# Two-layer kernel: state of the first layer as 64x64 blocks in four parts of the TensorE array, gradients in units of 1/64, new order of work

### What does this kernel compute?

```python
def step(carry, inp):
    W, bb = carry
    xq_c, xk_c, xv_c = inp
    lr = jax.nn.sigmoid(jnp.einsum('bhkc,hcd->bhkd', xk_c, theta) + tb)
    eta = token_eta * (BASE_LR * lr / HD)
    Z1 = xk_c @ W + bb
    mu = Z1.mean(-1, keepdims=True)
    std = jnp.sqrt(Z1.var(-1, keepdims=True) + EPS)
    x_hat = (Z1 - mu) / std
    y = g * x_hat + be
    grad_output = y - (xv_c - xk_c)
    gxh = grad_output * g
    grad_x = (HD * gxh - gxh.sum(-1, keepdims=True) - x_hat * (gxh * x_hat).sum(-1, keepdims=True)) / (HD * std)
    dW = jnp.einsum('bhkc,bhkd->bhcd', eta * xk_c, grad_x)
    db = (eta * grad_x).sum(-2, keepdims=True)
    Wn, bn = (W - dW, bb - db)
    Zq = xq_c @ Wn + bn
    ...
    out = xq_c + g * ((Zq - mu2) / std2) + be
    return ((Wn, bn), out)
```

### Which lines change?

- The state is stored as `Wst`, with the two heads of a pair one above the other (rows 0 to 63 and 64 to 127) and no zeros. The product with it (L1154) becomes 16 matmuls of 64 rows, 64 output rows and 64 columns where it was 8 of 128 rows, 64 output rows and 128 columns. The update's product (L1232) becomes 16 of 64x64 by 64 where it was 8 of 64 rows, 128 output rows and 128 columns. Heads go to different rows of the array and to different PSUM banks, batches to different output rows.
- The two products `z` and `zq` now share two PSUM banks, and one pair of bias matmuls of 512 columns sets both, where each had its own matmul of 512 columns.
- The state's update on DVE is one instruction over 128 partitions where it was two over 64.
- The two divisions by 64 on DVE (L764, L774) are gone: gamma products and targets carry 1/64, and the centring multiplies by 64 in the same instruction (`scalar_tensor_tensor`).
- The state takes no memset, and four instructions over 128 partitions centre it where there were eight over 64. `gg` is made by ACT, not POOL.
- The order of calls within a step is new on all four engines.

```diff
-        Wbd = sb("Wbd", [P, B, NP, P])
+        Wst = sb("Wst", [P, B, NP, HD])
...
-        zb, zqb, db_, misc = quad[:, 2, :], quad[:, 3, :], bank[6], bank[7]
+        z_of = quad[:, 2:4, 0:256].rearrange("p h (a c) -> p a h c", a=4)
+        zq_of = quad[:, 2:4, 256:512].rearrange("p h (a c) -> p a h c", a=4)
...
 def squares(s):
                     act.wait_ge(CHUNK["z_ready"], s + 1)
+                    if s >= 4:
+                        act.wait_ge(CHUNK["zq_ready"], s - 3)
...
             for s in range(4 * NC + 6):
-                if s:
-                    take_u(s)
-                take_turned(s - 2), take_xk(s)
+                take_xk(s), take_turned(s - 2), squares(s), squares_q(s), take_u(s)
                 if s % 2:
                     bias_high((s - 3) // 2)
-                squares(s), squares_q(s), deviation(s)
-                if s == 0:
-                    take_u(s)
-                take_keys(s), deviation_q(s), take_att(s - 2), take_queries(s)
+                deviation(s), take_queries(s), deviation_q(s), take_att(s - 2), take_keys(s)
...
-                    dve.wait_ge(CHUNK["gx_sum"], 2 * s + 1)
-                    dve.tensor_scalar(sm[:, u, 0, :], sm[:, u, 4, :], 1.0 / HD, None, ALU.mult).then_inc(CHUNK["gx_sum"], 1)
-                    dve.wait_ge(CHUNK["gx_sum"], 2 * s + 2)
-                    dve.tensor_tensor(g3(gw[:, u, :]), g3(gx[:, u, :]), per(sm[:, u, 0, :]), ALU.subtract).then_inc(CHUNK["gx_centred"], 1)
+
+            def centre(s):
+                if s in LIVE:
+                    u = s % 4
+                    dve.wait_ge(CHUNK["gx_sum"], s + 1)
+                    dve.scalar_tensor_tensor(out=g3(gw[:, u, :]), in0=g3(gx[:, u, :]), scalar=float(HD), in1=per(sm[:, u, 4, :]), op0=ALU.mult, op1=ALU.subtract).then_inc(CHUNK["gx_centred"], 1)
...
-                    dve.tensor_reduce(sm[:, u, 6, :], g3(t1[:, u, :]), AX_X, ALU.add).then_inc(CHUNK["gx_xhat_sum"], 1)
-                    dve.wait_ge(CHUNK["gx_xhat_sum"], 2 * s + 1)
-                    dve.tensor_scalar(sm[:, u, 5, :], sm[:, u, 6, :], 1.0 / HD, None, ALU.mult).then_inc(CHUNK["gx_xhat_sum"], 1)
+                    dve.tensor_reduce(sm[:, u, 5, :], g3(t1[:, u, :]), AX_X, ALU.add).then_inc(CHUNK["gx_xhat_sum"], 1)
...
-                    for hh in range(2):
-                        r = slice(64 * hh, 64 * hh + 64)
-                        st_ = Wbd[r, 2 * g:2 * g + 2, 4 * hf:4 * hf + 4, r]
-                        last = dve.tensor_tensor(st_, st_, dwb[r, :, :].rearrange("p k (a c) -> p k a c", a=4)[:, :, :, r], ALU.subtract)
-                    last.then_inc(CHUNK["state_updated"], 1)
+                    st_ = Wst[:, 2 * g:2 * g + 2, 4 * hf:4 * hf + 4, :]
+                    dve.tensor_tensor(st_, st_, dwb[:, :, 0:256].rearrange("p k (a c) -> p k a c", a=4), ALU.subtract).then_inc(CHUNK["state_updated"], 1)
...
             for s in range(4 * NC + 6):
-                sum_squares(s), sum_squares_q(s), rdev(s)
+                centre(s - 1), sum_squares(s), sum_squares_q(s), rdev(s), xhat(s), rdev_q(s)
                 if s % 2:
                     bias_low((s - 3) // 2)
-                xhat(s), rdev_q(s), normed(s), gradient(s), sum_gx_xhat(s), update(s - 2)
+                normed(s), rate_of(s - 1), gradient(s), update(s - 2), sum_gx(s), sum_gx_xhat(s)
...
-            pool.memset(Wbd[:, :, :, :], 0.0).then_inc(zeros_ready, 1)
...
             for s in range(4 * NC + 1):
-                part(s - 1), less(s - 1), rated(s - 1), scaled(s), gx_xhat(s)
+                scaled(s), gx_xhat(s), rated(s - 1), part(s), less(s)
...
+            def bias_rows(s):
+                if s < 4 * NC + 4:
...
+                    r = slice(32 * (s % 4), 32 * (s % 4) + 4)
+                    rows = Bhl[r, :].rearrange("p (a h c) -> p h a c", a=4, h=2)
+                    for h in range(2):
+                        pe.matmul(quad[:, 2 + h, :].rearrange("p (q a c) -> p q a c", q=2, a=4), pair[r, :], rows[:, h].unsqueeze(1).broadcast_to([4, 2, 4, HD]),
+                                  start=True, stop=False, skip_group_check=True)
...
                 for a in range(4):
-                    for k in range(2):
-                        last = pe.matmul(to[64 * k:64 * k + 64, a * P:(a + 1) * P], T[:, 4 * hf + a, 2 * g + k, :], Wbd[:, 2 * g + k, 4 * hf + a, :],
-                                         start=False, stop=True, skip_group_check=True)
+                    for h in range(2):
+                        for k in range(2):
+                            heads, toks, cols = slice(64 * h, 64 * h + 64), slice(64 * k, 64 * k + 64), slice(256 * q + 64 * a, 256 * q + 64 * a + 64)
+                            last = pe.matmul(quad[toks, 2 + h, cols], T[heads, 4 * hf + a, 2 * g + k, :], Wst[heads, 2 * g + k, 4 * hf + a, :],
+                                             start=False, stop=True, skip_group_check=True)
...
                     for a in range(4):
-                        for k in range(2):
-                            r, c = slice(64 * k, 64 * k + 64), slice(a * P, (a + 1) * P)
-                            last = pe.matmul(dwb[:, k, c], XK[r, s % 4, c], gw[r, s % 4, c], start=True, stop=True, skip_group_check=True)
+                        for h in range(2):
+                            for k in range(2):
+                                toks, c = slice(64 * k, 64 * k + 64), slice(a * P + 64 * h, a * P + 64 * h + 64)
+                                last = pe.matmul(dwb[64 * h:64 * h + 64, k, 64 * a:64 * a + 64], XK[toks, s % 4, c], gw[toks, s % 4, c],
+                                                 start=True, stop=True, skip_group_check=True)
...
             for s in range(4 * NC + 6):
-                if s:
-                    target(s)
-                turn(s - 2), bias_rows(s), XK_(s), state(s)
-                if s == 0:
-                    target(s)
-                keys(s), att(s - 2), dW(s - 2), queries(s)
-                if s % 2 == 0:
-                    bias(s // 2 - 1)
+                XK_(s), bias_rows(s), state_q(s), state(s), target(s)
+                if s % 2:
+                    bias((s - 3) // 2)
+                queries(s), att(s - 2), keys(s), dW(s - 2), turn(s - 1)
```

More of the change, by code:

```diff
@@ L157, in build @@
         AT = piece(9).rearrange("p (u w) -> p u w", u=4)
-        zb, zqb, db_, misc = quad[:, 2, :], quad[:, 3, :], bank[6], bank[7]
+        z_of = quad[:, 2:4, 0:256].rearrange("p h (a c) -> p a h c", a=4)
+        zq_of = quad[:, 2:4, 256:512].rearrange("p h (a c) -> p a h c", a=4)
+        by_pair = lambda t: t.rearrange("p (a h c) -> p a h c", a=4, h=2)
+        db_, misc = bank[6], bank[7]
         dwb = quad[:, 0:2, :]
@@ L267, in build @@
             "wk_high", "wk_low", "wu_ready", "wu_high", "wu_low", "wq_high", "wq_low", "theta_scaled", "theta_ready"))
-        target_ready, bias_ready, bias_placed, bias_first_high, weights_centred, upper_centred, wog_ready = (sem(n) for n in (
-            "target_ready", "bias_ready", "bias_placed", "bias_first_high", "weights_centred", "upper_centred", "wog_ready"))
+        target_ready, bias_ready, bias_placed, bias_first_high, weights_centred, wog_ready = (sem(n) for n in (
+            "target_ready", "bias_ready", "bias_placed", "bias_first_high", "weights_centred", "wog_ready"))
         wq_turned, wq_turned_taken, out_weights, out_weights_taken = (sem(n) for n in ("wq_turned", "wq_turned_taken", "out_weights", "out_weights_taken"))
@@ L443, in _ @@
                 act.activation(xnT[:, b * S:(b + 1) * S], bank[b][:, :], ACT.Copy).then_inc(xn_turned_taken, 1)
+            act.wait_ge(gamma_loaded, 16)
+            act.activation(gg[:, :], gamB[:, :], ACT.Square, scale=HD ** -0.5).then_inc(wu_high, 1)
             act.wait_ge(wu_ready, 2)
-            act.activation(wuh[:, :], wu[:, :], ACT.Copy).then_inc(wu_high, 1)
+            act.activation(wuh[:, :], wu[:, :], ACT.Copy, scale=1.0 / HD).then_inc(wu_high, 1)
             def keys(m, n, src):
@@ L465, in squares @@
                     act.wait_ge(CHUNK["z_ready"], s + 1)
-                    act.activation(sqz[:, :], zb, ACT.Square).then_inc(CHUNK["z_squared"], 1)
+                    if s >= 4:
+                        act.wait_ge(CHUNK["zq_ready"], s - 3)
+                    act.activation(by_pair(sqz[:, :]), z_of, ACT.Square).then_inc(CHUNK["z_squared"], 1)
             def deviation(s):
@@ L501, in squares_q @@
                     act.wait_ge(CHUNK["zq_ready"], s - 3)
-                    act.activation(sq2[:, :], zqb, ACT.Square).then_inc(CHUNK["zq_squared"], 1)
+                    act.activation(by_pair(sq2[:, :]), zq_of, ACT.Square).then_inc(CHUNK["zq_squared"], 1)
             def deviation_q(s):
@@ L665, in _ @@
                 dve.tensor_tensor(by_chunk(xtl, b), bank[b][:, :].rearrange("p (i c) -> p i c", c=K), by_chunk(xth, b), ALU.subtract).then_inc(CHUNK["tokens_low"], 1)
-            dve.wait_ge(zeros_ready, 2)
             dve.wait_ge(w_mean_ready, 1)
-            for b in range(B):
```

(101 more changed lines are left out.)

### What did one profiled run look like?

The page is one execution under the profiler, slowest core; times in us unless marked ns, Lnnn a source line. Parts: engine busy times, 40 slices in busy tenths (PEclk is TensorE's granted clock), DMA queues, the critical chain, the costliest instruction groups (busy, mean ns, idle before and its releaser), DMA issues.

```text
span 1028.7 us, 16635 instructions
## 1 busy us (share of the span) xinstructions
PE 929.5 (90%) x6216; PEld 651.3 (63%) x6216; DVE 832.1 (81%) x1276; ACT 557.7 (54%) x826; POOL 626.5 (61%) x575
## 2 busy tenths in 40 slices
PE   2688899999999789779999999999999999999993
PEld 1456678778787667755565566656656666566552
DVE  7778999998998752678888888888897888878882
ACT  3334555555555436254666565657656666666560
POOL 5464666666666300195966696678668766866690
PEclk9989999999999989989999999999999999999997
DMA  8000000000000030220110122011111111121010
GB/s 223 16 1 1 2 1 1 2 1 1 2 2 2 1 82 2 82 72 6 55 59 13 52 69 70 19 42 60 62 30 53 60 45 29 60 71 34 30 41 26
DMA packets 25006, 38.13 MB, mean 37 GB/s; under 512 B 9336, under 2 KB 15500, under 8 KB 22880
## 3 DMA queue, kind: packets, MB, share of 16 engines
q1 hardware_dynamic: 23296, 34.81, 11.2%
q10 hardware_dynamic: 1632, 2.27, 0.7%
HBM read 28.29 MB, written 1.44 MB: 29 GB/s over the span
## 4 chain that ended last, share of the span: by engine, by line
PE 54%; POOL 18%; DVE 13%; issue 8%; ACT 5%; DMA 1%; SPq 1%; POOLq 0%; ACTq 0%; DVEq 0%
POOL hdl L1090 10%; PE bank L1117 9%; PE bank L1119 7%; PE bank L1118 7%; PE quad L1158 5%; PE bank L1379 5%; POOL hdh L1088 4%; PE bank L1268 3%; PE quad L1243 3%; ACT ex L626 2%; PE quad L1152 2%; PE quad L1420 2%; PE quad L1315 1%; PE bank L1208 1%; PE bank L1350 1%
## 5 line engine op out<-in xcount | busy, mean ns | idle before, releaser
L933 DVE TENSOR_REDUCE mx<-quad 128x4 f32<-128x2048 f32 x64 | 146.3, 2286 | 40.1 <-PE quad L1410 40.0
L1088 POOL CAST hdh<-xn 128x512 fp32r<-128x512 f32 x96 | 66.3, 690 | 143.7 <-ACT xn L611 143.7
L626 ACT ACTIVATE ex<-quad 128x2048 f32<-128x2048 f32 x64 | 120.6, 1884 | 50.1 <-PE quad L1420 49.9
L1090 POOL TENSOR_TENSOR hdl<-hd,hdh 128x512 fp32r<-128x512 f32 x96 | 129.7, 1351 | 7.7
L1090 POOL TENSOR_TENSOR hdl<-xn,hdh 128x512 fp32r<-128x512 f32 x96 | 128.8, 1341 | 7.7
L611 ACT ACTIVATE hd<-bank,b1c 128x512 f32<-128x512 f32 x128 | 88.1, 688 | 64.0 <-POOL hdl L1090 33.5
L1117 PE MATMUL bank<-hdh,W2h 128*128 128x512 f32 x256 | 111.3, 435 | 2.7 <-DVE hdl L943 2.7
L611 ACT ACTIVATE xn<-bank,b1c 128x512 f32<-128x512 f32 x128 | 87.9, 687 | 34.3 <-POOL hdl L1090 19.5
L1119 PE MATMUL bank<-hdl,W2h 128*128 128x512 f32 x256 | 101.0, 395 | 0.0
L1118 PE MATMUL bank<-hdh,W2l 128*128 128x512 f32 x256 | 100.7, 393 | 0.0
L1117 PE MATMUL bank<-cH,W1h 128*128 128x512 f32 x192 | 81.2, 423 | 0.7 <-DVE cL L960 0.7
(11 more groups left out here) (295 smaller groups left out, 2275.4 us busy)
## 6 DMA issues: line engine op xcount, KB each, us to landing
cwB<-gate_rows SPq DMA_DIRECT2D x16, 1024.0 KB, 4.7
kx<-kqh SPq DMA_DIRECT2D x32, 64.0 KB, 2.1
qx<-kqh SPq DMA_DIRECT2D x32, 64.0 KB, 2.1
ex<-in_L_ffn_W SPq DMA_DIRECT2D x1, 1024.0 KB, 5.4
kx<-kql SPq DMA_DIRECT2D x16, 64.0 KB, 2.1
qx<-kql SPq DMA_DIRECT2D x16, 64.0 KB, 2.1
num<-ob SPq DMA_DIRECT2D x16, 64.0 KB
rec<-rec_rows SPq DMA_DIRECT2D x32, 32.0 KB, 2.1
```

Source lines behind the costliest of these rows:

```text
L626: act.activation(ex[:, t % 2, :, :], quad[:, :, :], ACT.Exp, scale=float(AD) ** -0.5).then_inc(ROUND["exps_ready"], 1)
L933: dve.tensor_reduce(mx[:, t, :], quad[:, :, :], AX_X, ALU.max, negate=True).then_inc(ROUND["score_max"], 1)
L1088: pool.tensor_copy(hdh[:, m % RING, :], tile(n)).then_inc(ROUND["pool_split"], 1)
L1090: pool.tensor_tensor(hdl[:, m % RING, :], tile(n), hdh[:, m % RING, :], ALU.subtract).then_inc(ROUND["pool_split"], 1)
```

### What were the times without the change?

| what | value |
|---|---|
| time, median of 3 runs | 1027.67 us (1027.58 to 1029.29) |
| the profiled execution's own time | 1030.62 us |
| its span | 1028.7 us |
| busy share of the span: PE, PEld, DVE, ACT, POOL | 90%, 63%, 81%, 54%, 61% |
| before the first step of the scan | 0 to about 45 us |
| steps of the scan while the choice is mixed in | xhat (L751) at 51.67, 60.95, 70.82, 85.52, 96.70 and 105.91 us |
| steps in the middle | bias row (L1152) at 125.27, 135.88, 145.29, 153.88 and 161.29 us |
| second layer | from about 430 us to the end |

### Faster or slower?

New time over old: 0.9587, so faster.

The kernel after takes 985.25 us (median of 4 runs, 984.48 to 988.05), the kernel before beside it 1028.1 us. The ratio is 0.9587, with a 95% interval of 0.9566 to 0.9607: 42.8 us less. The profiled execution of after has a span of 985.9 us. All of the gain lies in the first layer: from the transposes with which the second layer starts (426.4 us before, 383.4 us after) to the end of the span it is 602 us in both.

The account below looks back on a forecast made before the run. It took TensorE's work on the state's blocks to bound the middle of the scan. Savings of 20 us in middle steps, 8 us in the first six and 2 us at the start, less 4 us of waits, gave 1001 us, range 972 to 1022.

Parts of the forecast that it names:

- TensorE sets the step of about 9.0 us: Middle of the scan: TensorE, busy for all of 100 us, sets the step as the sum of its own groups.
- Size of the blocks' saving: State products and update on TensorE: 0.6 us a step, plus 0.15 us for array shape, in some 26 steps: 20 us.
- 28 ns: Time of a 64-column record on TensorE, from the rates' 56 ns at halved speed: a gain of 0.4 us a step.
- one change of array shape less: TensorE in some 26 steps: one change of array shape fewer saves 0.15 us a step.
- 1.5 us a step as what all four parts could reach: State products and update on TensorE: the gain could reach 1.5 us with all four array parts at work.
- DVE loses 1.5 us a step, 8 us in the first six steps: First six steps, DVE on the chain: two divisions and half the 1.38 us update go, about 1.5 us a step.
- 2 us for the start: Start of the scan: it loses POOL's centring in halves, worth 2 us.
- 4 us for new waits between z and zq: Products z and zq, now sharing banks: new waits take back some 4 us of the gain.
- The way to the other side: TensorE's short records keep the rates' 56 ns: 2.2 us more in 28 steps, 1080 us; chance of slower 0.11.

### Why was the prediction right, and where its steps missed?

**The main cause.** The kernel is 42.8 us faster because the 64x64 blocks of the state take 1.3 us of every step off TensorE, the engine that was full, and because the change also clears what would have stopped the step next. The four corners were measured: before 1028 us; the blocks alone 1015.4 us; all the rest without the blocks 1020.3 us; both 985.25 us. Each part alone gives 12.7 and 7.8 us, both at once 42.8 us, so 22 us belong to neither by itself.

**TensorE sets the step of about 9.0 us: right.** The prediction read it from 100 us busy of 100 us. With the blocks undone and all else kept, TensorE was again busy for 100 of 100 us and the kernel took 1020.3 us. After the change the step is 7.67 us, 1.34 us less, and 1.28 us of that is what TensorE's two groups of matmuls lost.

**Size of the blocks' saving: the mechanism right, the term too small.** The prediction priced a record of 64 columns at 28 ns, which is 0.4 us a step, settled on 0.6 us and, with 0.15 us for one change of array shape less, on 20 us in all. Measured were 17 ns in the products and 19 ns in the update, about 1.3 us a step, and the 26 steps from the sixth normalization to the last are 34.5 us shorter together. The 28 ns came from the rates' product, 56 ns a record of 16 columns, halved for its slow stretch. But those records use two parts of the array side by side, all with the full 128 rows, while the new ones use four. In the kernel after, both kinds run in the same slow stretch of the scan's start: 64 records of the rates take 3.5 us, 55 ns each, and 32 of the new records 1.06 us, 33 ns each, against 17 ns in the middle. So halving for the slow stretch was about right, and taking the rates for the model was not. That the order of the halves matters was then shown directly: with the same matmuls listed one half of the rows (and with it one PSUM bank) after the other, the products went from 1.09 to 1.49 us, the update from 0.62 to 0.91 us, and the kernel from 985.25 to 1003.7 us. The prediction had named 1.5 us a step as what all four parts could reach, and bet on less. For the change of shape, 0.15 us in the prediction, at most 0.06 us is left: the step fell by 1.34 us and the two groups of matmuls lost 1.28 us.

**What the prediction left out: the next bound.** It summed TensorE's groups and gave the new order of work no part at all. That sum alone would have been wrong for the blocks alone, which take 1015.4 us, since the step there stops at 8.5 us with TensorE only 91% busy. There GpSimd's five instructions, 5.9 us, stand in one ring with two waits for DVE, 0.81 and 1.64 us. Taking DVE's two divisions out of it brought 1002.15 us; the new orders of calls on top bring 985.25 us. How much of these last 17 us comes from GpSimd's order, which places the scaling of the step before in the wait, and how much from the other engines', is not shown. The prediction was saved by the change having all of that in it, not by having seen the need.

**DVE loses 1.5 us a step, 8 us in the first six steps: far too large.** The start of the scan and its first steps won 6.7 us together up to the sixth normalization, where 10 us were foreseen (8 us there and 2 us for the start, of which 1.0 us came). From the first normalization to the sixth it is 54.24 us before and 48.54 us after. With DVE's small costs put back into the kernel after it is 49.96 us, so they account for 1.4 of these 5.7 us; with the blocks undone and the rest kept it is 49.69 us. So neither these costs nor the blocks are most of the gain there; the runs don't separate the rest. DVE's costs are 1.2 us a step when put back, because the division of 0.64 us was no work of 0.64 us: it is an instruction of 8 elements per partition, its twin takes 0.17 us, and put back into the kernel after it takes 0.34 us. They matter in the middle too, where the prediction had given them nothing: put back, they make DVE busy for 97.6 of 100 us and the kernel takes 997.1 us, 11.9 us more.

**4 us for new waits between z and zq: not in the middle, but such waits are there at the ends.** In the middle TensorE is busy for 30.50 of 30.66 us of a chunk in the kernel after, so the shared banks cost at most 0.16 us a chunk. Over the whole scan its bias product waits 5.2 us in six waits for DVE's last reading of zq, 1.4 us of it in the first steps and 3.4 us in the last ones, where it waited 1.2 us before. What these waits cost the kernel was not measured.

**The way to the other side: short records that keep 56 ns, 1080 us: did not happen.** They took 17 to 19 ns, and 23 to 28 ns even with the halves of the rows apart (1.49 us for 64 and 0.91 us for 32 records).

The result lies inside the range of 972 to 1022 us, 16 us below the predicted 1001 us, and most of that is the mis-sized record: 1.3 us a step for 0.75 us. Term by term, the 26 middle steps gave 34.5 us where 20 us were foreseen, and the start with the first steps 6.7 us where 10 us were; that these two misses have opposite signs is luck.

### What carries over to other kernels?

When the full engine is made shorter, the saving is only worth what the next ring of waits leaves: before trusting a sum of one engine's work, add up one turn of the other engines' instructions and their waits for each other (here 8.5 us behind a step of 9.0 us). Small f32 matmuls of 64 rows and 64 output rows followed each other at 17 to 19 ns a record here when spread over four parts of the array, but only with neighbours in the list that fall into different halves of the rows, each half with its own PSUM bank. And a new order on one engine has to come with that of the engines that wait for it: moved alone, one list of five calls cost 100 us.

### What did the runs show of the hardware that was not expected?

**A tiny DVE instruction takes longer and ends with GpSimd's.** In the kernel before, the division of 8 elements per partition takes 0.64 us in the one place and 0.17 us in the other. DVE and, in the second fence, POOL, timeline of before:

```profile
207.90 0.69 DVE L766 TENSOR_TENSOR arena<-arena,sm 128x512 f32<-128x512 f32 x1
...
209.22 0.17 DVE L774 TENSOR_SCALAR sm<-sm 128x8 f32<-128x8 f32 x1
```

```profile
206.55 1.28 POOL L1043 TENSOR_TENSOR arena<-arena 128x512 f32<-128x512 f32 x1 [0.81 <-DVE arena L760]
```

The long one, 207.23 to 207.87 us, ends with GpSimd's instruction, at 206.55 + 1.28 = 207.83 us; the short one runs while GpSimd is idle (its next instruction starts at 209.47 us). The same shows the other way round in the kernel after, where GpSimd's L1052 takes 1.50 us instead of the 1.04 us of L1049 before:

```profile
203.38 0.91 DVE L779 SCALAR_TENSOR_TENSOR arena<-arena,sm 128x512 f32<-128x512 f32 x1
...
203.70 1.50 POOL L1052 TENSOR_TENSOR arena<-arena,sm 128x512 f32<-128x512 f32 x1
```

It starts while DVE's instruction with two inputs from SBUF still has 0.59 us to run, and it is 0.46 us longer. When a tiny instruction like the division was put back into the kernel after, it took 0.34 us, from 161.76 to 162.10 us, and ended again with GpSimd's, at 162.08 us:

```profile
161.03 1.05 POOL L1073 TENSOR_TENSOR arena<-arena,sm 128x512 f32<-128x512 f32 x1
```

The Trainium skill, page "SBUF — State Buffer", section "SBUF: two separate sides", tells of a port pair that DVE and GpSimd share as an exclusive lock, which goes to whichever starts first: a GpSimd instruction, or one of DVE in a 2-port mode or with two SBUF inputs. These lengths agree, but no run here took the neighbour away, so the cause is read from the times and not shown by an experiment.

**Records of 64 columns in four parts of the array follow each other at 17 ns.** The Trainium skill, page "TensorEngine Tiling (Array Packing)", section "Instruction Overhead", gives each matmul about 60 cycles, which at 2.4 GHz is an estimate of 25 ns. The 64 records in 1.09 us, 17 ns each, lie below it, so for a record it is no floor here when neighbours lie in different parts of the array. Two records make one f32 matmul of the program, and such a matmul took 34 ns, which lies above it.
